# A two-layer decoder on one core: the queries of the second layer's heads are copied into a buffer with contiguous groups before the score products load them as weights

## The chip, the cores and the metric

The kernel runs on one core of a Trainium2 chip, in one launch. The metric is the device time of an execution in microseconds. Besides unprofiled runs there is one profiled execution, from which all rows below come.

## The reference

The program computes two decoder layers on `x` of 4 batches x 256 positions x 256 channels, each with a self attention, a cross attention and a feed-forward part. The part that matters here is the second layer's self attention. It is an attention between the 16 heads of one position, not between positions:

```python
def _L1_attn_ref(x, w_qkv, b_qkv, w_out, b_out):
    qkv = (x @ w_qkv.T + b_qkv).reshape(b, n, 3, H, c // H)      # H = 16, c // H = 16
    q, k, v = (qkv[:, :, 0], qkv[:, :, 1], qkv[:, :, 2])
    attn = jnp.einsum('bnhd,bngd->bnhg', q, k) / jnp.sqrt(jnp.float32(c))
    attn = jax.nn.softmax(attn, axis=-1)
    out = jnp.einsum('bnhg,bngd->bnhd', attn, v)
    out = out.transpose(0, 2, 1, 3).reshape(b, n, c)
    return out @ w_out.T + b_out
```

All of it is computed in float32.

## The kernel before

Five engines work through lists of named pieces that stand in the table `ORDERS`, one list per engine, written out by hand. Each engine executes its list strictly in that order; a piece waits on semaphores for what it needs. TensorE writes to eight banks of PSUM (`PS`), each with a pair of semaphores, full and free.

The pieces of the second layer's self attention, for batch b of 4:

- `a_mm b.g` (DVE lines 1966 and 1968, ACT lines 2482 and 2484): the projection to queries, keys and values for one batch, with the bias added on the way into `bqkv`. The SP queue writes this to a scratch tensor in HBM (`scrq`, line 738) and reads it back in another layout (line 752) into `qk4`, which is a view of the buffer `R1`. The read of queries and keys raises the semaphore `qkr b`. The even partitions hold the heads' values, the odd ones a mask constant loaded before.
- In `qk4` queries, keys and values have 1024 elements per partition each. `groups(b, part, rows)` views them as 8 groups of 128, and the elements of one group are 8 apart: `"p (x r) -> p r x", r=8`.
- `us i`, 16 units, four per batch (`unit(i)`). TensorE makes 8 products of a group of queries (the weights) with a group of keys (the moving operand), each with 32 rows of the array and 128 x 128 results, for two bands of 32 rows in turn; units with even and odd number use different halves of the rows. A product is `mm(...)` at line 849, and the profile shows it as two passes, each with a weight load (PEld) and a matmul. Then VectorE takes the negative maxima of the 8 groups (line 1980) and ScalarE the exponentials (line 2502).
- `un i`: row sums and reciprocals on VectorE (lines 1987, 1989), and their product with the probabilities on GpSimd (line 2733).
- `ut i`: eight transposes of probabilities on TensorE (`tr(...)`, line 857), copied from PSUM by VectorE (line 1996) and ScalarE. `vtr b.h`: four transposes of value groups, which are the weights there, against the identity.
- `upv i`, for odd i: the product with the values, copied by VectorE (line 2005). `ao_m b`: the output projection, added to `x` by VectorE in two steps (lines 2011, 2013).

Units 0 to 7 alternate with the transposes and projections of later batches, units 8 to 15 with the second cross attention (`xs`, `xt`, `xpv`), whose score products have 32 rows as well and contiguous operands. `xpv` is copied by VectorE at line 2045.

On TensorE the units run as three together (0 to 2), then 3, 4, 5, 6, 7 singly, 8 and 9 together, 10, 11, 12 singly, 13 and 14 together, and 15. Before the change `u_s` on TensorE waits for `qkr b` itself.

Of the kernel before, what the change touches and what calls it, by code (L numbers as in the profile page):

```python
# [52 lines left out]
def half(h):  # L53
# [30 lines left out]
    "DVE": (  # L84
# [271 lines left out]
def program(nc, D):  # L356
    ctx = ExitStack()
    with ctx:
# [3 lines left out]
        def sem(name):  # L362
            if name not in sems:
                sems[name] = ctx.enter_context(nc.semaphore(name))
            return sems[name]

        def sb(name, shape, dt=F32):
            return ctx.enter_context(nc.sbuf_tensor(name, shape, dt))
# [6 lines left out]
        def fills(name, *args):  # L375
            return [Fill(B[b], full[b], free[b], k, f) for b, k, f in P.fills[(name, *args)]]
# [22 lines left out]
        def view(R, off, *shape, parts=128):  # L399
            n = int(np.prod(shape))  # L400
            v = R[0:parts, off:off + n]
            if len(shape) == 2:
                v = v.rearrange("p (a b) -> p a b", b=shape[1])
            elif len(shape) == 3:
                v = v.rearrange("p (a b c) -> p a b c", b=shape[1], c=shape[2])
            return v
# [31 lines left out]
        fg = fgu[:, :, :].rearrange("p a b -> p (a b)")  # L438
# [85 lines left out]
        xs = r2c(256)  # L524
# [12 lines left out]
        late = sb("late", [128, 1296])[:, :]  # L537
# [83 lines left out]
        def groups(b, part, rows):  # L621

            return qk4[b % 2][rows, 1024 * part:1024 * part + 1024].rearrange("p (x r) -> p r x", r=8)

        def chunk(b, part, c):

            return qb[b % 2][:, part].rearrange("p (j c a m) -> p c j a m", j=4, a=16, m=4)[:, c]
# [5 lines left out]
        def unit(i):  # L633

            return i // 4, i % 2, i // 2 % 2

        def slot(kind, i):
            return P.slot[kind, i] % 3
# [16 lines left out]
        def held(kind, i, stage):  # L655

            n = 4 if stage == 2 else 3
            k = P.slot[kind, i]
            if k < n:
                return []  # L660
            was, j = P.items[k - n]
            return fills(STAGES[was][stage], j // 2 * 2 + 1 if stage == 2 else j)
# [184 lines left out]
        def _(e):  # L847
            def mm(out, l, r, start, stop):
                return e.matmul(out, l, r, start=start, stop=stop, skip_group_check=True)  # L849
# [9 lines left out]
            def room(u):  # L859
                if u.k:  # L860
                    e.wait_ge(u.free, u.k)
# [416 lines left out]
            def vtr(b, hf):  # L1278
                u = fill("vtr", b, hf)
                e.wait_ge(sem(f"vr{b}"), 16)  # L1280
                if b < 2:
                    e.wait_ge(sem(f"d_m4{b}"), 16)
                room(u)
                v = groups(b, 2, slice(0, 128))
                for i in range(4):
                    a = tr(u.t[:, i * 128:i * 128 + 128], v[:, 4 * hf + i])
                a.then_inc(u.full, 1)

            def spare(name, i):

                if ("spare", name, i) not in P.fills:
                    return None
                u = fill("spare", name, i)
                room(u)
                return u

            def u_s(i):
                b, jp, rh = unit(i)
                us = fills("us", i)
                e.wait_ge(sem(f"qkr{b}"), 32)  # L1300
                if b < 2:
                    e.wait_ge(sem(f"d_m4{b}"), 16)
                for u in us:
                    room(u)
                extra = spare("us", i)
                for r in range(4):
                    if extra:
                        other = slice(64 - 64 * jp, 128 - 64 * jp)
                        mm(extra.t[:, 0:128], groups(b, 0, other)[:, 4 * rh + r], groups(b, 1, other)[:, 4 * rh + r], True, True)
                    for jj in range(2):  # L1310
                        rows = slice(64 * jp + 32 * jj, 64 * jp + 32 * jj + 32)
                        a = mm(us[jj].t[:, r * 128:r * 128 + 128], groups(b, 0, rows)[:, 4 * rh + r],
                               groups(b, 1, rows)[:, 4 * rh + r], True, True)
                        if r == 3:
                            a.then_inc(us[jj].full, 1)
# [10 lines left out]
            def u_pv(i):  # L1326
                b, _, rh = unit(i)
                u = fill("upv", i)
                if i % 4 == 1:
                    w = fill("vtr", b, 1)  # L1330
                    e.wait_ge(w.free, w.k + 1)
                for w in fills("ut", i - 1) + fills("ut", i):
                    e.wait_ge(w.free, w.k + 1)
                room(u)
                for r in range(4):
                    for j in range(4):
                        a = mm(u.t[32 * j:32 * j + 32, r * 128:r * 128 + 128], va4[b % 2][:, 4 * rh + r, 32 * j:32 * j + 32],
                               PTu[slot_t("u", i - 1 + j // 2)][:, 4 * (j % 2) + r, :], True, True)
                a.then_inc(u.full, 1)
# [230 lines left out]
            def ed(q):  # L1570
# [7 lines left out]
                for h in range(2):  # L1578
# [9 lines left out]
                    "rms1": rms1, "selT": selT, "qkv": qkv_, "qkT": qkT_, "fS": fS, "fT": fT, "fO": fO, "fW": fW,  # L1588
                    "rms2": rms2, "gu": gu, "down": down, "put": put, "l1_tr": l1_tr, "a_mm": a_mm,
                    "vtr": vtr, "us": u_s, "ut": u_t, "upv": u_pv, "ao_m": ao_m, "x_kv": x_kv, "xp_tr": xp_tr, "xp_q": xp_q, "xs": x_s, "xt": x_t,  # L1590
                    "xpv": x_pv, "xe_t": xe_t, "xe_o": xe_o, "xe_m": xe_m, "rt_tr": rt_tr, "rt_g": rt_g, "rk": rk,
                    "mn": mn, "mc": mc, "ms": ms, "et": et, "eu": eu, "eh": eh, "ed": ed, "w": w}
# [6 lines left out]
        def _(e):  # L1599
# [350 lines left out]
            def a_mm(b, g):  # L1950
# [19 lines left out]
                        own.mark(a)  # L1970
                a.then_inc(u.free, 1)

            def u_s(i):
                us, m = fills("us", i), slot("u", i)
                b0 = PAIRS[m][0]
                for u in us:
                    e.wait_ge(u.full, u.f + 1)
                for w in held("u", i, 0):
                    e.wait_ge(w.free, w.k + 1)
                e.tensor_reduce(mxx[m], PS[:, b0:b0 + 2, :].rearrange("p b (g n) -> p (b g) n", g=4), X, ALU.max,  # L1980
                                negate=True).then_inc(sem("u_nm"), 1)
# [268 lines left out]
            def out():  # L2250
# [7 lines left out]
                for q in range(4):  # L2258
# [7 lines left out]
                    "x0_z": x0_z, "x0_gb": x0_gb, "x0_exp": x0_exp, "x0_add": x0_add, "x0_stat2": x0_stat2,  # L2266
                    "x0_xh2": x0_xh2, "x0_sc": x0_sc, "rest": rest, "pick": pick, "gather": gather, "rms1": rms1,
                    "qkv": qkv_, "rot": rot, "fS": fS, "fN": fN, "fO": fO, "fW": fW, "rms2": rms2, "gu": gu,
                    "down": down, "padd": padd, "l1_stat": l1_stat, "l1_xh": l1_xh, "a_mm": a_mm, "us": u_s, "un": un, "ut": u_t,
                    "upv": u_pv, "ao_m": ao_m, "xp_stat": xp_stat, "xp_xh": xp_xh,  # L2270
                    "xs": x_s, "xpv": x_pv, "xe_t": xe_t, "xe_m": xe_m, "rt_stat": rt_stat, "rt_xh": rt_xh, "rt_g": rt_g,
                    "rt_k": rt_k, "rt_p": rt_p, "mn": mn, "mc": mc, "ms": ms, "eu": eu, "eh": eh, "ed": ed,
# [636 lines left out]
```

## Time and profile before

| | us |
|---|---|
| median of 3 runs | 778.24 |
| lowest, highest | 778.17, 784.31 |
| the profiled execution | 783.2 |
| its span in the profile | 781.3 |
| TensorE busy | 678.3 |
| VectorE busy | 475.5 |
| ScalarE busy | 375.7 |
| GpSimd busy | 286.8 |

The span is what the profiler records from the first to the last instruction; the time of the execution is 1.9 us longer. A busy share is an average over stages with different limits. In a row of the timeline, `x16` is the number of instructions merged, and the brackets give the idle time before them and what ended it. PE is TensorE's matmuls, PEld its weight loads, DVE VectorE, ACT ScalarE, POOL GpSimd, SPq the DMA issues of the SP queue.

### The profile page before, as it was taken

How to read it: one execution, taken by the hardware profiler on the slowest of the kernel's cores; microseconds unless marked ns; L12 is line 12 of the kernel's file. 1: busy time of each engine (PE TensorE's matmuls, PEld its weight loads, DVE VectorE, ACT ScalarE, POOL GpSimd, SP SyncE). 2: the span in 40 equal slices, each digit the busy share in tenths (PEclk: the TensorE clock that was granted, in tenths of full speed). 3: DMA queues.
4: the chain of work that ended last, by engine and by line, in shares of the span. 5: the costliest groups of instructions: out<-in, count | busy, mean ns of one | idle time of the engine just before them, and what ended most of it. 6: DMA issues, size and time to landing. Idle time of an engine off the chain costs nothing.

```text
span 781.3 us, 15742 instructions
## 1 busy us (share of the span) xinstructions
PE 678.3 (87%) x5129; PEld 465.0 (60%) x5136; DVE 475.5 (61%) x1413; ACT 375.7 (48%) x1026; POOL 286.8 (37%) x279
## 2 busy tenths in 40 slices
PE   8989999999978998979898899998688869999950
PEld 5766777777634576767775676665544435545520
DVE  2476658888766925555674485566446445655555
ACT  2465555665610431354546646776454344655520
POOL 3044344545510001132240130144347674565651
PEclk9999999999999999988999799999589999999985
DMA  8999999200242003621200002954245666777767
GB/s 331 274 349 350 350 349 362 122 1 1 109 162 108 1 1 134 196 81 46 67 25 28 1 1 62 411 210 177 93 132 134 143 122 133 146 140 141 144 116 230
DMA packets 86077, 116.89 MB, mean 150 GB/s; under 512 B 8364, under 2 KB 77293, under 8 KB 84974
## 3 DMA queue, kind: packets, MB, share of 16 engines
q1 hardware_dynamic: 70140, 97.71, 38.4%
q0 software_dynamic: 11168, 14.75, 10.9%
q10 hardware_dynamic: 4690, 3.43, 1.6%
q8 instruction: 43, 0.70, 0.4%
q14 instruction: 36, 0.29, 0.1%
HBM read 59.82 MB, written 56.04 MB: 148 GB/s over the span
## 4 chain that ended last, share of the span: by engine, by line
PE 32%; DMA 5%; issue 4%; DVE 4%; ACT 3%; another core or an unknown queue 1%; POOL 1%; ACTq 1%; SPq 1%; POOLq 0%; DVEq 0%
PE PS L849 25%; PE PS L857 7%; DMA y<-fwd 2%; DMA y<-late,fwd 1%; ACTq L2615 1%; DMA xg<-xr,pos 1%; POOL y L2775 1%; DMA W_all<-y 1%; DVE few L1980 1%; ACT R L2502 1%; ACT ws L2284 1%; DMA xT<-xg 0%; POOL xg L2756 0%; DVE few L2033 0%
## 5 line engine op out<-in xcount | busy, mean ns | idle before, releaser
L849 PE MATMUL PS<-R 32*128 32x128 f32 (+11 forms) x1048 | 138.0, 376 | 7.8 <-ACT R L2284 1.8
L849 PE MATMUL PS<-W_all,fgu 128*64 x372 | 110.7, 444 | 10.1 <-issue 3.7
L849 PE MATMUL PS<-ws,fgu 128*64 128x352 f32 (+1 forms) x372 | 111.0, 444 | 0.5 <-issue 0.5
L849 PEld LDWEIGHTS PS<-R 32*128 32x128 f32 (+5 forms) x1048 | 86.4, 197 | 41.6 <-issue 24.8
L2284 ACT ACTIVATE R<-PS 128x512 f32<-128x512 f32 (+5 forms) x136 | 67.6, 546 | 44.6 <-PE PS L857 31.8
L857 PE MATMUL PS<-ident,R 128*128 128x128 f32 (+1 forms) x504 | 75.1, 290 | 9.7 <-POOL R L2733 3.9
L849 PEld LDWEIGHTS PS<-W_all,fgu 128*64 128x64 f32 x372 | 48.3, 138 | 57.8 <-issue 25.2
L857 PEld LDWEIGHTS PS<-ident,R 128*128 128x128 f32 (+1 forms) x504 | 58.4, 150 | 31.0 <-issue 16.9
L2284 ACT ACTIVATE ws<-W_all 128x960 f32 x62 | 58.8, 995 | 23.9 <-issue 22.6
L2733 POOL TENSOR_TENSOR R<-R 128x1024 f32<-128x1024 f32 x16 | 30.3, 1900 | 100.3 <-DVE R L1989 100.2
L2687 POOL TENSOR_TENSOR R<-R 128x512 f32<-128x512 f32 x44 | 44.9, 1041 | 56.8 <-DVE R L1716 56.8
L2677 POOL TENSOR_TENSOR rs<-rs,mh 128x1 f32<-128x1 f32 x48 | 26.8, 561 | 91.8 <-DVE rs L1617 91.5
L2775 POOL DMA_INDIRECT y<-late,fwd x30 | 46.7, 1556 | 30.1 <-DVE late L2248 16.4
L2366 ACT ACTIVATE R<-PS,R 128x256 f32<-128x256 f32 x88 | 40.4, 473 | 28.9 <-DVE R L1708 28.9
L1701 DVE TENSOR_REDUCE R<-PS 128x2 f32<-128x512 f32 x64 | 41.1, 683 | 20.9 <-PE PS L849 20.5
L849 PEld LDWEIGHTS PS<-ws,fgu 128*64 128x64 f32 x372 | 48.4, 138 | 1.7 <-issue 1.7
L2502 ACT ACTIVATE R<-PS,few 128x128 f32<-128x128 f32 x128 | 34.6, 396 | 16.8 <-DVE few L1980 16.7
L2638 ACT ACTIVATE fwd<-PS 128x176 f32<-128x176 f32 x62 | 19.5, 317 | 46.4 <-PE PS L849 29.0
L2775 POOL DMA_INDIRECT y<-fwd x20 | 31.7, 1585 | 26.4 <-DMA y<-fwd 9.7
L2756 POOL DMA_INDIRECT xg<-R x24 | 23.6, 981 | 41.8 <-DVE few L2033 27.4
L2284 ACT ACTIVATE xT<-PS 128x256 f32<-128x256 f32 (+1 forms) x32 | 13.3, 441 | 50.5 <-PE PS L857 49.1
L849 PE MATMUL PS<-negm,identb 128*128 128x512 bf16 (+1 forms) x146 | 32.9, 337 | 5.4 <-DVE fwd L2045 2.2
(342 smaller groups left out, 1543.5 us busy)
## 6 DMA issues: line engine op xcount, KB each, us to landing
xg<-zrow SPq DMA_DIRECT2D x28, 1088.0 KB, 12.4
W_all<-in_wgu SPq DMA_DIRECT2D x2, 3360.0 KB
xh<-xg SPq DMA_DIRECT2D x74, 68.0 KB
y<-zrow SPq DMA_DIRECT2D x2, 2304.0 KB, 16.1
W_all<-in_wgu SPq DMA_DIRECT2D x1, 4320.0 KB
R<-in_wqkv SPq DMA_DIRECT2D x1, 4096.0 KB, 21.2
scrq<-bqkv SPq DMA_DIRECT2D x12, 256.0 KB, 3.0
R<-scrq SPq DMA_DIRECT2D x12, 256.0 KB, 3.1
```

Of the source, the lines that this page charges most:

```text
L849: return e.matmul(out, l, r, start=start, stop=stop, skip_group_check=True)
L857: return e.transpose(out, a, ident[:, :] if idt is None else idt)
L1701: own.mark(e.tensor_reduce(mx[s][:, :, hh], us[hh].t[:, :].rearrange("p (q k) -> p q k", q=2), X, ALU.max))
L2284: return e.activation(out, a, ACT.Copy)
L2366: a = e.activation(Pr[2 * (j % 3) + hh][:, qc, :], us[hh].t[:, qc * 256:qc * 256 + 256], ACT.Exp, bias=nb[s][:, qc, hh:hh + 1], scale=SA, ...
L2502: a = e.activation(Pu[m][:, g, :], us[jj].t[:, r * 128:r * 128 + 128], ACT.Exp, bias=mxx[m][:, g:g + 1], scale=1.0)
L2638: e.activation(sg[j % 2], u.t[:, 0:176], ACT.Silu).then_inc(sem("sg"), 1)
L2677: e.tensor_tensor(v[1], v[0], mh[:, 0:1], ALU.pow).then_inc(sem("rstd"), 1)
L2687: e.tensor_tensor(p, p, rc[j % 2][:, :, hh:hh + 1].to_broadcast([128, 2, 256]), ALU.mult).then_inc(sem("norm"), 1)
L2733: e.tensor_tensor(Pu[m], Pu[m], rcu[m].rearrange("p (g o) -> p g o", o=1).to_broadcast([128, 8, 128]), ALU.mult).then_inc(sem("un"), 1)
L2756: e.indirect_dma_start(out=D["xg"][:, :], out_offset=bass.IndirectOffsetOnAxis(ap=posi[b % 2][:, i:i + 1], axis=0), in_=xr[:, i // 6, :], ...
L2775: e.indirect_dma_start(out=D[f"y{y}"][0:to, :], out_offset=bass.IndirectOffsetOnAxis(ap=toi[j % NYS][rows, :], axis=0), in_=ys[j % NYS][ro ...
```

## The change

A new piece `uq b` on VectorE copies the 8 groups of a batch's queries, on all 128 partitions, from `qk4` into a buffer in which each group's 128 elements are contiguous. It is two `tensor_copy` instructions, for 6 and for 2 groups (768 and 256 elements per partition), since the free places are two. The buffers are unused parts of `fgu` for batches 0 and 2, and of `late` for 1 and 3. TensorE no longer waits for `qkr b` but for the semaphore `uq`, which counts these copies, and loads the queries from the new buffer. The keys are read as before.

```diff
@@ ORDERS, "DVE" @@
-        "a_mm.1.2 us.0 a_mm.2.0 us.1 us.2 a_mm.2.2 un.0 un.1 un.2 ut.0 ut.1 us.3 upv.1 ut.2 un.3 us.4 "
+        "a_mm.1.2 uq.0 us.0 a_mm.2.0 us.1 us.2 a_mm.2.2 un.0 un.1 un.2 ut.0 ut.1 us.3 upv.1 ut.2 un.3 uq.1 us.4 "
...
+        qg = [view(fg, 1536, 6, 128), view(fg, 3840, 2, 128)], [view(late, 0, 6, 128), view(late, 768, 2, 128)]
+
+        def query(b, rows, g):
+
+            return qg[b % 2][g // 6][rows, g % 6]
...
             def u_s(i):
                 b, jp, rh = unit(i)
                 us = fills("us", i)
-                e.wait_ge(sem(f"qkr{b}"), 32)
-                if b < 2:
-                    e.wait_ge(sem(f"d_m4{b}"), 16)
+                e.wait_ge(sem("uq"), 2 * b + 2)
...
                     for jj in range(2):
                         rows = slice(64 * jp + 32 * jj, 64 * jp + 32 * jj + 32)
-                        a = mm(us[jj].t[:, r * 128:r * 128 + 128], groups(b, 0, rows)[:, 4 * rh + r],
+                        a = mm(us[jj].t[:, r * 128:r * 128 + 128], query(b, rows, 4 * rh + r),
                                groups(b, 1, rows)[:, 4 * rh + r], True, True)
...
+            def uq(b):
+                e.wait_ge(sem(f"qkr{b}"), 32)
+                if b < 2:
+                    e.wait_ge(sem(f"d_m4{b}"), 16)
+                q = groups(b, 0, slice(0, 128))
+                e.tensor_copy(qg[b % 2][0], q[:, 0:6]).then_inc(sem("uq"), 1)
+                e.tensor_copy(qg[b % 2][1], q[:, 6:8]).then_inc(sem("uq"), 1)
```

The other two copies stand in VectorE's list in front of `us.8` (behind `ao_m.0`) and in front of `us.12` (behind `xpv.5`).

VectorE's queue between unit 3 and unit 4, before (line 2005 is `upv.1`, 1996 `ut.2`, 1987 and 1989 `un.3`, 1980 the maxima of unit 4):

```order
L2005 COPY fwo<-PS 128x512 [waits bank2_full]
L1996 COPY R<-PS 128x512 [waits bank4_full]
L1987 TENSOR_REDUCE R<-R 128x8 [waits bank1_free,bank0_free]
L1989 RECIPROCAL R<-R 128x8 [waits dve]
L1980 TENSOR_REDUCE few<-PS 128x8 [waits bank2_free,bank3_free,bank3_full,bank2_full]
```

And after the change, with its own line numbers (1999 and 2001 are `un.3`, 1982 and 1983 `uq.1`):

```order
L2017 COPY fwo<-PS 128x512 [waits bank2_full]
L2008 COPY R<-PS 128x512 [waits bank4_full]
L1999 TENSOR_REDUCE R<-R 128x8 [waits bank1_free,bank0_free]
L2001 RECIPROCAL R<-R 128x8 [waits dve]
L1982 COPY late<-R 128x768 [waits d_m41,qkr1]
L1983 COPY late<-R 128x256
L1992 TENSOR_REDUCE few<-PS 128x8 [waits bank2_free,bank3_free,bank3_full,bank2_full]
```

The two copies have come in behind the sums of unit 3.

VectorE's queue in front of unit 8, after the change (2023 and 2025 are the two additions of `ao_m.0`, then `uq.2`, then the maxima of units 8 and 9); before, the two copies are missing and all else is the same:

```order
L2008 COPY R<-PS 128x512 [waits bank0_full]
L2023 TENSOR_TENSOR x<-PS,x 128x512 [waits bank7_full]
L2025 TENSOR_TENSOR x<-x,fgu 128x512 [waits bank7_free]
L1982 COPY fgu<-R 128x768 [waits qkr2]
L1983 COPY fgu<-R 128x256
L1992 TENSOR_REDUCE few<-PS 128x8 [waits bank4_free,bank5_free,bank5_full,bank4_full]
L1992 TENSOR_REDUCE few<-PS 128x8 [waits bank0_free,bank1_free,bank1_full,bank0_full]
```

TensorE's queue at unit 4, before (the last transposes of unit 2, then the unit):

```order
L857 MATMUL PS<-ident,R 128x128 [waits bank5_free]
L857 MATMUL PS<-ident,R 128x128 x3
L849 MATMUL PS<-R 128x128 [waits bank2_free,bank3_free,d_m41,qkr1]
L849 MATMUL PS<-R 128x128 x7
L857 MATMUL PS<-ident,xh 128x128 [waits xh_l1,bank7_free]
```

And after:

```order
L863 MATMUL PS<-ident,R 128x128 [waits bank5_free]
L863 MATMUL PS<-ident,R 128x128 x3
L855 MATMUL PS<-R,late 128x128 [waits bank3_free,bank2_free,uq]
L855 MATMUL PS<-R,late 128x128 x7
```

Nothing has moved on TensorE; the unit's first product waits for another semaphore, and its weights are in `late`. The same holds for the other fifteen units.

## Rows read from the trace of the kernel before

**Rows 1.** The page: busy time by engine; the chain that ended last, by engine

```profile
PE 678.3 (87%) x5129; PEld 465.0 (60%) x5136; DVE 475.5 (61%) x1413; ACT 375.7 (48%) x1026; POOL 286.8 (37%) x279
...
PE 32%; DMA 5%; issue 4%; DVE 4%; ACT 3%; another core or an unknown queue 1%; POOL 1%; ACTq 1%; SPq 1%; POOLq 0%; DVEq 0%
```

**Rows 2.** Busy time by stretch, 325.5 to 457.2 us (PEclk: granted clock)

```profile
325.50:457.20 131.70, 117.99 (x927) 93.34 (x928) 77.71 (x126) 69.96 (x211) 31.64 (x21) 0.88 0.15 46
```

**Rows 3.** Line 849 in unit 4: ns min/median/max, matmuls and weight loads

```profile
L849 PE MATMUL PS<-R x16: 410/416/602, 349.9 to 351.7; 32*128 32x128 f32 x16
...
L849 PEld LDWEIGHTS PS<-R x16: 308/332/333, 349.9 to 351.5; 32*128 32x128 f32 x16
```

**Rows 4.** Line 849, one unit of the cross attention, same columns

```profile
L849 PEld LDWEIGHTS PS<-R x8: 181/186/187, 408.4 to 408.7; 32*128 32x128 f32 x8
L849 PE MATMUL PS<-R x8: 270/373/377, 408.4 to 408.9; 32*128 32x128 f32 x4, 32*128 32x256 f32 x4
```

**Rows 5.** Line 857: transposes of values (x4), then of contiguous probabilities (x8)

```profile
L857 PE MATMUL PS<-ident,R x4: 274/276/347, 334.7 to 335.1; 128*128 128x128 f32 x4
...
L857 PEld LDWEIGHTS PS<-ident,R x4: 185/193/207, 334.6 to 335.0; 128*128 128x128 f32 x4
...
L857 PEld LDWEIGHTS PS<-ident,R x8: 139/140/143, 372.4 to 373.1; 128*128 128x128 f32 x8
L857 PE MATMUL PS<-ident,R x8: 272/273/329, 372.4 to 373.2; 128*128 128x128 f32 x8
```

**Rows 6.** Timeline around unit 4: start, us, engine, line, operation, [idle before]

```profile
349.73 1.21 DVE L1987 TENSOR_REDUCE R<-R 128x8 f32<-128x1024 f32 x1
...
349.87 2.28 PE L849 MATMUL PS<-R 32*128 32x128 f32 x16
...
350.97 0.20 DVE L1989 RECIPROCAL R<-R 128x8 f32<-128x8 f32 x1
351.26 1.90 POOL L2733 TENSOR_TENSOR R<-R 128x1024 f32<-128x1024 f32 x1 [9.67 <-DVE R L1989]
```

**Rows 7.** Timeline around unit 8

```profile
377.79 1.09 PE L857 MATMUL PS<-ident,R 128*128 128x128 f32 x8 [1.36 <-POOL R L2733]
...
380.54 3.44 PE L849 MATMUL PS<-R 32*128 32x128 f32 x32
...
381.38 0.69 DVE L2013 TENSOR_TENSOR x<-x,fgu 128x512 f32<-128x512 f32 x1
```

**Rows 8.** Timeline around unit 12

```profile
434.70 0.42 DVE L2045 COPY R<-PS 128x256 f32<-128x256 f32 x1 [3.37 <-PE PS L849]
...
435.23 2.61 PE L849 MATMUL PS<-R 32*128 32x128 f32 x18
...
438.21 3.44 PE L849 MATMUL PS<-R 32*128 32x128 f32 x32
```

**Rows 9.** Timeline around unit 0, and DMA issues there (us to landing)

```profile
318.25 1.16 SPq L752 DMA_DIRECT2D R<-scrq  x2
...
325.54 4.60 PE L849 MATMUL PS<-R 32*128 32x128 f32 x48
...
327.97 1.23 DVE L1980 TENSOR_REDUCE few<-PS 128x8 f32<-128x1024 f32 x1 [6.71 <-PE PS L849]
...
R<-scrq SPq DMA_DIRECT2D x4, 256.0 KB, 3.0
```

**Rows 10.** Lines 1646, 1996 and 2045 of VectorE: ns min/median/max

```profile
L1646 DVE CAST cqs0h<-R x2: 426/426/426, 18.2 to 97.8; 128x512 fp32r<-128x512 f32 x2
...
L1996 DVE COPY R<-PS x12: 637/681/692, 339.5 to 463.3; 128x512 f32<-128x512 f32 x12
...
L2045 DVE COPY R<-PS x8: 414/424/425, 419.1 to 526.5; 128x256 f32<-128x256 f32 x8
```

**Rows 11.** Busy time by stretch, two at the lower clock (0.50)

```profile
353.40:360.10 6.70, 6.70 (x25) 5.40 (x24) 1.69 (x4) 2.26 (x9) 0.00 (x0) 0.50 0.00 0
...
438.80:448.90 10.10, 8.19 (x48) 6.57 (x45) 6.54 (x12) 6.89 (x25) 3.77 (x2) 0.50 0.00 0
```

More of the change, by code:

```diff
@@ L1308, in u_s @@
                         other = slice(64 - 64 * jp, 128 - 64 * jp)
-                        mm(extra.t[:, 0:128], groups(b, 0, other)[:, 4 * rh + r], groups(b, 1, other)[:, 4 * rh + r], True, True)
+                        mm(extra.t[:, 0:128], query(b, other, 4 * rh + r), groups(b, 1, other)[:, 4 * rh + r], True, True)
                     for jj in range(2):
                         rows = slice(64 * jp + 32 * jj, 64 * jp + 32 * jj + 32)
-                        a = mm(us[jj].t[:, r * 128:r * 128 + 128], groups(b, 0, rows)[:, 4 * rh + r],
+                        a = mm(us[jj].t[:, r * 128:r * 128 + 128], query(b, rows, 4 * rh + r),
                                groups(b, 1, rows)[:, 4 * rh + r], True, True)
@@ L2268, in _ @@
                     "qkv": qkv_, "rot": rot, "fS": fS, "fN": fN, "fO": fO, "fW": fW, "rms2": rms2, "gu": gu,
-                    "down": down, "padd": padd, "l1_stat": l1_stat, "l1_xh": l1_xh, "a_mm": a_mm, "us": u_s, "un": un, "ut": u_t,
+                    "down": down, "padd": padd, "l1_stat": l1_stat, "l1_xh": l1_xh, "a_mm": a_mm, "uq": uq, "us": u_s, "un": un, "ut": u_t,
                     "upv": u_pv, "ao_m": ao_m, "xp_stat": xp_stat, "xp_xh": xp_xh,
```

4 rows, old and new, of the table ORDERS are left out of this document.

## The prediction

> **What bounds the kernel now.** I read the page first, then the stretch in which the second layer's heads are computed, then single units of work in it, and at last the rows around each place where the change puts a wait. TensorE is busy for 87% of the span and carries most of the chain that ended last; VectorE carries little of it [rows 1]. In the stretch from 325.5 to 457.2 us, which holds all 16 units of score products, TensorE is busy 118.0 of 131.7 us and VectorE 77.7 [rows 2]. So time taken off TensorE's score products comes off the span, and a wait put in front of them is added to it, while VectorE has room as long as nobody waits for it.
>
> A unit is 8 score products of 32 rows. Each is two passes in the trace, so a unit shows 16 loads and 16 matmuls, and the two groups of 32 rows work side by side: eight steps. Both operands are read with a step of eight elements. In such a unit a load takes 308 to 333 ns and a matmul 410 to 602 [rows 3]. The cross attention's products have the same 32 rows and 128 columns, with both operands contiguous: loads 181 to 187 ns, matmuls from 270 ns [rows 4]. A whole unit takes 2.28 us [rows 6]: the first pass 0.60 and seven steps of (2.28 - 0.60)/7 = 0.240 us. With contiguous operands a step of 128 columns is 0.109 us: eight transposes take 1.09 us [rows 7], the first 0.329 [rows 5].
>
> The question is whose step of eight costs this, since the change mends the weights alone. Three rows answer. The last matmul of a unit has no load beside it and still takes 410 ns [rows 3] against 270 [rows 4], so 140 ns more come from the keys that stream through. The first pass takes 602 ns [rows 3], and the contiguous one is some 372 (the median of 373 in [rows 4]): of the 230 between them the load explains 308 - 181 = 127, the keys the other 103. And the transposes of the values load weights with that step against a contiguous identity: loads 193 instead of 140 ns, yet the matmul's median is 276 instead of 273 [rows 5]. A slow load behind a running stream costs next to nothing; a slow stream costs its full length.
>
> **What the change takes away.** The load becomes one of about 184 ns. Where a unit starts from an empty array, the first load is exposed: 127 ns less. The 16 units make 12 such starts: one run of three units (4.60 us, [rows 9]), one pair of 3.44 us [rows 7] and a second like it later, and nine single ones. That is 12 x 0.127 = 1.5 us. In the steps behind it the stream of keys stays. It takes 0.24 us if the step is the stream alone, and about 2 x 0.109 = 0.218 if part of the step was waiting for the load, so each step gains 0 to 0.022. The steps: 9 x 7 in the single units, (4.60 - 0.60)/0.24 = 17 in the three, 2 x (3.44 - 0.60)/0.24 = 24 in the pairs, 104 together: 0 to 2.3 us. I take half, 1.2. The gain is 2.7 us, bounds 1.5 and 3.8.
>
> **What the change adds.** Per batch VectorE copies 768 and 256 elements per partition. The trace shows no copy between buffers at such a step, so I bound it [rows 10]. From PSUM, 512 elements take 0.681 us and 256 take 0.424: 1.00 ns per element and 0.167 fixed, hence 0.938 + 0.424 = 1.36 us. The cast from buffer to buffer takes 0.426 for 512, 0.506 ns per element: 0.556 + 0.297 = 0.85. If the step doubles the read as it does for TensorE, 2.0 ns per element: 1.71 + 0.68 = 2.39. I take 1.36, the nearest rows by operation; ends 0.85 and 2.39. For the hand-over to the next engine I add 0.1 us, after GpSimd's 351.26 behind VectorE's 350.97 + 0.20 [rows 6].
>
> Four times 1.36 us of VectorE's time would be hidden, if the copies stood early in its queue. They don't: each stands directly in front of the first unit of its batch, behind whatever is queued there, and TensorE works in order.
> - Batch 0 (uq.0): VectorE is idle for 6.71 us up to 327.97, from 321.3. The reads of the scratch tensor that TensorE needs are issued by 318.25 + 1.16 and land in 3.0, by about 322.4; the copies end near 323.8, and unit 0 starts at 325.54 [rows 9]. Nothing, with 1.7 us to spare (0.7 at the slow copy).
> - Batch 1 (uq.1): unit 4 starts at 349.87. VectorE is then in the row sums of unit 3 (349.73, 1.21 us, and the reciprocal to 351.17) [rows 6]. Before, unit 4 didn't need them. Now: 351.17 + 1.36 + 0.1 = 352.63. Late by 2.76 (2.25 to 3.79).
> - Batch 2 (uq.2): unit 8 starts at 380.54, straight behind the output projection of batch 0. VectorE's two additions for that projection run behind it, the second to 381.38 + 0.69 = 382.07 [rows 7]; the copies are behind them. 382.07 + 1.36 + 0.1 = 383.53. Late by 2.99 (2.48 to 4.02).
> - Batch 3 (uq.3): unit 12 starts at 435.23, and VectorE ends a copy from PSUM at 434.70 + 0.42 = 435.12 [rows 8]. 435.12 + 1.46 = 436.58. Late by 1.35 (0.84 to 2.38).
>
> Queued on TensorE behind each waiting unit are the next unit, transposes and projections; ScalarE waits for the unit's maxima, GpSimd for the sums after it. The other engines are idle at these places, and there is no spare work in front. The waits sum to 7.1 us (5.6 to 10.2).
>
> **The clock.** TensorE's granted clock in this stretch is 0.88 on average [rows 2]. Behind units 4 and 5 it falls to the half level, 1.2 GHz, for 6.7 us, and during units 13 and 14 for 10.1 [rows 11]. Both follow units of 32 rows. Three more gaps of up to 3 us can set such a stretch or shift one onto denser work. At worst half of its length is lost, 3.4 us for one as long as the first. A unit itself does not feel it: the second pair keeps its 3.44 us [rows 8], though the clock is 0.50 from 438.8 us on [rows 11]. I add 1 us; the ends, chosen from that, are a shorter such stretch less, -2, and a little more than a long one on top, +4.
>
> **The sum.** -2.7 + 7.1 + 1.0 = +5.4 us. The profiled execution took 783.2 us, with a span of 781.3, so it would come to 788.6. It is one of the slower kind: the median of the runs is 778.24, and one of the three shows 784.31. From the median the same sum gives 783.6. Low end: -3.8 + 5.6 - 2 = -0.2, 778; high end: -1.5 + 10.2 + 4 = +12.7, 791.
>
> **Rivals.**
> - The weights were the bound after all, and the keys stream free: each step falls from 0.240 to 0.109. 104 x 0.131 + 1.5 = 15.1 us less, against 7.1 of waits and no clock term: 778.24 - 8.0 = 770.2, faster. For it speaks that loads are the longest in this very unit; against it the 410 ns of the matmul without a load beside it. 6%.
> - The waits are absorbed: TensorE is held up elsewhere soon after, so that the same time passes anyway, as by 1.36 us at 377.79, where it waits for GpSimd [rows 7]. Against it: that wait hangs on the unit before, which is late as well. Then the result is the gain alone, with a microsecond of waits left: 776.5. 14%.
> - Copies and GpSimd collide, and the copies read slowly: slower than forecast. uq.1 is released at the same moment as GpSimd's product of 1.90 us [rows 6]. If the second copy has to stand behind it, the wait of batch 1 grows by about 1.0 us; with the slow copy three waits grow by 3.1 together: 783.6 + 4.1 = 787.7. It decides from a copy of about 1.9 us per batch. 20%. The Trainium skill, VectorE: DVE Perf Modes, section on the 2x_2P mode, lets a one-source copy within SBUF take both read ports, and SBUF — State Buffer, section on its two sides, makes the shared pair an exclusive lock against GpSimd. By these the copies would take 0.85 us and collide at batch 1 alone, 783.6 - 1.5 + 1.0 = 783.1; no row here shows the lock.
>
> The forecast itself has 60%. A change under 1% (7.8 us) is about what a measurement of this kernel can't tell from none. Faster by over 1% is below 770.5: half of the first rival and little else, 4%. Slower by over 1% is above 786.0: a third of the forecast's own spread and most of the last rival, 33%. The rest, 63%.
>
> **What would show it.** Right: loads of the units near 184 ns instead of 332, but matmuls still above 380 and a unit of about 2.0 to 2.2 us; TensorE idle for 2 to 3 us in front of units 4 and 8 and 1 to 2 in front of unit 12, released by the copy; none in front of unit 0; copies of about 0.94 and 0.42 us. Wrong: a unit of 1.3 us (the keys are free), copies over 1.2 us, or TensorE's idle time before other work falling by as much as these waits add.

## The result, and the profile after

| | before | after |
|---|---|---|
| median of the runs, us | 778.20 (777.25 to 784.31, 4 runs) | 790.49 (786.36 to 791.29, 4 runs) |
| ratio to before, 95% interval | | 1.0132 (1.0079 to 1.0185) |
| profiled execution / its span, us | 783.2 / 781.3 | 790.31 / 788.4 |
| mean granted clock in it | 0.940 | 0.926 |

The change makes the kernel slower by 1.3%: 12 us by the medians, 10 by the means. The forecast was 783.6, with 778 to 791 as its range. Some executions of a kernel are slower, at a lower clock; ratios here leave these out, medians and means count them (of e3_keys seven in ten were of that kind).

The page of after, busy time by engine and the chain that ended last, against [rows 1]:

```profile
PE 678.6 (86%) x5136; PEld 461.9 (59%) x5136; DVE 482.3 (61%) x1421; ACT 375.5 (48%) x1026; POOL 287.7 (36%) x279
...
PE 30%; DMA 4%; DVE 3%; issue 3%; ACT 1%; POOL 1%; SPq 1%; ACTq 0%; POOLq 0%; DVEq 0%
```

TensorE is as busy as before and the span longer: it waits more (seven of its matmuls are missing from the trace of before). VectorE has 8 more instructions, the copies, and 6.8 us more of busy time. The stretch from the start of unit 0 to the end of unit 15, busy time by engine (length, PE, PEld, DVE, ACT, POOL, granted clock), against [rows 2]:

```profile
323.70:467.30 143.60, 122.83 (x928) 93.80 (x928) 82.53 (x132) 69.97 (x211) 32.17 (x21) 0.81 0.14 42
```

The same work takes 143.6 us where it took 131.7. Of the 11.9 us, TensorE's idle time is 20.8 - 13.7 = 7.1. Its busy time is 4.8 up with the same instructions, and that is the odd part: the units themselves are shorter. The clock is 0.81 instead of 0.88. This is one execution of each, and the two spans differ by 7.1 us only: unit 0 starts 1.8 us earlier in after, and what follows unit 15 takes 3.0 us less.

Unit 4 in after, ns min/median/max of its weight loads and matmuls, against [rows 3]:

```profile
L855 PEld LDWEIGHTS PS<-R,late x16: 281/307/328, 354.5 to 356.1; 32*128 32x128 f32 x16
L855 PE MATMUL PS<-R,late x16: 406/412/575, 354.5 to 356.4; 32*128 32x128 f32 x16
```

The weights come from the new buffer (late), contiguous, and the matmul's median hardly moves. The first pass is 27 ns shorter, and the loads behind the slow stream of keys are recorded at 307, not at the 184 that I had expected.

The timeline of TensorE, the units' own rows in after (start, length, [idle before]), against [rows 6 to 9]:

```profile
323.78 4.13 PE L855 MATMUL PS<-R,fgu 32*128 32x128 f32 x48
340.71 2.21 PE L855 MATMUL PS<-R,fgu 32*128 32x128 f32 x16
354.52 2.23 PE L855 MATMUL PS<-R,late 32*128 32x128 f32 x16 [4.03 <-DVE late L1983]
357.31 2.23 PE L855 MATMUL PS<-R,late 32*128 32x128 f32 x16
370.32 2.11 PE L855 MATMUL PS<-R,late 32*128 32x128 f32 x16
...
387.28 3.14 PE L855 MATMUL PS<-R,fgu 32*128 32x128 f32 x32 [2.57 <-DVE fgu L1983]
...
444.33 2.11 PE L855 MATMUL PS<-R,late 32*128 32x128 f32 x16 [1.01 <-DVE late L1983]
447.40 3.33 PE L855 MATMUL PS<-R,late 32*128 32x128 f32 x32
```

There are the three waits, 4.03 + 2.57 + 1.01 = 7.6 us, all for the second copy, and none in front of unit 0. The units: the three together 4.13 instead of 4.60, the pairs 3.14 and 3.33 instead of 3.44, three single ones at 2.21 to 2.23 and six at 2.11 instead of 2.28. That is 0.47 + 0.30 + 0.11 + 1.2 = 2.1 us less. So TensorE's other work in the stretch takes 4.8 + 2.1 = 6.9 us more than before.

Around unit 4, all engines (VectorE, GpSimd), against [rows 6]; then the copies by line, min/median/max:

```profile
350.29 1.21 DVE L1999 TENSOR_REDUCE R<-R 128x8 f32<-128x1024 f32 x1
...
351.54 0.20 DVE L2001 RECIPROCAL R<-R 128x8 f32<-128x8 f32 x1
351.65 0.81 DVE L1982 COPY late<-R 128x768 f32<-128x768 f32 x1
351.82 2.41 POOL L2745 TENSOR_TENSOR R<-R 128x1024 f32<-128x1024 f32 x1 [11.30 <-DVE R L2001]
352.38 2.09 DVE L1983 COPY late<-R 128x256 f32<-128x256 f32 x1
```

```profile
L1982 DVE COPY fgu<-R x2: 846/856/866, 319.5 to 386.1; 128x768 f32<-128x768 f32 x2
L1982 DVE COPY late<-R x2: 810/828/847, 351.7 to 443.1; 128x768 f32<-128x768 f32 x2
...
L1983 DVE COPY fgu<-R x2: 377/382/388, 320.3 to 386.8; 128x256 f32<-128x256 f32 x2
L1983 DVE COPY late<-R x2: 389/1240/2090, 352.4 to 443.9; 128x256 f32<-128x256 f32 x2
```

The copies take 0.81 to 0.87 and 0.38 to 0.39 us, 1.24 a batch, except batch 1's second: 2.09. GpSimd's product is issued during the first copy and takes 2.41 instead of 1.90 [rows 6], ending at 354.23. The second copy ends at 354.47, 0.24 us behind it. Each seems to have stood until the other was done: the product's 1.90 us behind the first copy's end (352.46) gives 354.36, and the second copy's 0.38 behind the product's end gives 354.61, both within 0.14 us of the trace.

### The profile page after: what moved, and what is told of

The parts are those of the page before. It is cut to its first block and busy times, and to the rows that moved or that the text cites. A ratio compares the mean times of both kernels' runs of the same rounds, so it can differ in the third digit from the quotient of the medians.

```text
span 788.4 us, 15751 instructions
## 1 busy us (share of the span) xinstructions
PE 678.6 (86%) x5136; PEld 461.9 (59%) x5136; DVE 482.3 (61%) x1421; ACT 375.5 (48%) x1026; POOL 287.7 (36%) x279
## 5 line engine op out<-in xcount | busy, mean ns | idle before, releaser
L855 PE MATMUL PS<-R 128*64 128x256 f32 (+12 forms) x792 | 105.6, 354 | 7.7 <-DVE R L2120 2.1
L863 PE MATMUL PS<-ident,R 128*128 128x128 f32 (+1 forms) x504 | 77.8, 297 | 10.0 <-POOL R L2745 3.5
L855 PEld LDWEIGHTS PS<-R 128*64 128x64 f32 (+7 forms) x792 | 57.4, 152 | 38.5 <-issue 20.2
L863 PEld LDWEIGHTS PS<-ident,R 128*128 128x128 f32 (+1 forms) x504 | 60.7, 153 | 32.5 <-issue 18.9
L1705 DVE TENSOR_REDUCE R<-PS 128x2 f32<-128x512 f32 x64 | 41.1, 684 | 20.8 <-PE PS L855 20.5
```

Of the source, the lines that this page charges most:

```text
L863: return e.transpose(out, a, ident[:, :] if idt is None else idt)
L1705: own.mark(e.tensor_reduce(mx[s][:, :, hh], us[hh].t[:, :].rearrange("p (q k) -> p q k", q=2), X, ALU.max))
```

## The experiments

The theory: TensorE, the engine of the score products, pays for the waits, since the copies stand late in VectorE's queue; the contiguous weights gain little, since the keys still stream with the old step. The rivals: the weights' gain is there and the waits cost more; or the copies themselves cost, waited for or not.

### Which operand bounds a step

Three kernels without copies and waits, made from the kernel before, in which TensorE reads dense blocks of 128 columns instead of the groups: e2_weights for the weights, e3_keys for the keys, e4_both for both (their score products multiply other numbers). The edit of e4_both:

```diff
-  a = mm(us[jj].t[:, r * 128:r * 128 + 128], groups(b, 0, rows)[:, 4 * rh + r],
-         groups(b, 1, rows)[:, 4 * rh + r], True, True)
+  a = mm(us[jj].t[:, r * 128:r * 128 + 128], dense(b, 0, rows, 4 * rh + r),
+         dense(b, 1, rows, 4 * rh + r), True, True)
```

> The kernel before with no copy and no new wait; the score products load as weights 128 contiguous elements of the same rows instead of every eighth, which are other numbers of the queries, so the scores are not the reference's. It is the pure gain of contiguous weights. Theory 1, the keys' stream bounds a step: a unit goes from 2.28 to 2.0 to 2.2 us, steps 0.218 to 0.24, kernel 1.5 to 3.8 us faster than before. Rival, the weights bound it: steps 0.109, a unit near 1.3 us, 13 to 15 us faster.

Measured: 779.41 us, ratio 1.0033 (0.9996 to 1.0069): no gain. The units are 2.11 to 2.24 us as theory 1 had it, but its 1.5 to 3.8 us did not come.

> The kernel before with the keys read as 128 contiguous elements and the weights still every eighth; the keys are other numbers, so the scores are not the reference's. Theory 1 says that a load of every eighth element takes as long as such a stream: the steps stay at 0.21 to 0.24 and the kernel gains 0 to 3 us. If the keys alone were the bound: steps near 0.13 or less, units near 1.3 us, 10 to 13 us faster.

Measured: 784.63 us, ratio 0.996 (0.989 to 1.004): no gain that can be told. The ratio rests on three executions; the mean of all ten is 4.2 us above the kernel before's. The units are 2.17 to 2.28 us.

> The kernel before with both operands of the score products read as 128 contiguous elements, no copy and no wait; both are other numbers, so the scores are not the reference's. Theory 1: loads of 184 ns, matmuls of 272, steps of 0.109, a unit of 1.1 to 1.3 us; 12 to 15 us faster than before, less what other waits and the clock take back. If something else than the step of eight bounds these products: steps stay above 0.2 and it gains under 4 us.

Measured: 767.64 us, ratio 0.982 (0.974 to 0.990). The kernel before has 779.18 beside it: 11.5 us by the medians and 14 by the ratio, where 12 to 15 were expected. Each edit by itself gains nothing, both together do. A unit's rows in e2_weights, then e3_keys, then e4_both:

```profile
L853 PEld LDWEIGHTS PS<-R x16: 283/306/333, 353.4 to 355.0; 32*128 32x128 f32 x16
L853 PE MATMUL PS<-R x16: 406/411/577, 353.4 to 355.3; 32*128 32x128 f32 x16
```

```profile
L853 PEld LDWEIGHTS PS<-R x16: 307/330/335, 351.7 to 353.3; 32*128 32x128 f32 x16
L853 PE MATMUL PS<-R x16: 339/397/599, 351.7 to 353.4; 32*128 32x128 f32 x16
```

```profile
L853 PEld LDWEIGHTS PS<-R x15: 181/187/187, 350.5 to 351.3; 32*128 32x128 f32 x15
L853 PE MATMUL PS<-R x13: 270/270/372, 350.5 to 351.3; 32*128 32x128 f32 x13
```

With either operand on the old step, loads stay near 300 ns and matmuls near 400. With both dense they are 187 and 270, and a unit takes 1.16 us. So a step is about as long as the slower of the two, and 0.02 us longer where both are slow. The forecast's reading of the keys was right, but "a slow load behind a running stream costs next to nothing" was not: with dense keys the load is the bound. The row that it came from [rows 5] has a load of 193 ns beside a matmul of 276, shorter than its stream; here the load of 330 is longer than the stream of 270.

### What the waits cost

e1_early is the changed kernel with three of the copies earlier in VectorE's order:

```diff
-  ... ut.0 ut.1 us.3 upv.1 ut.2 un.3 uq.1 us.4 ... ut.6 ao_m.0 uq.2 us.8 ... xs.7 xpv.5 uq.3 us.12
+  ... ut.0 ut.1 uq.1 us.3 upv.1 ut.2 un.3 us.4 ... ut.6 uq.2 ao_m.0 us.8 ... xs.7 uq.3 xpv.5 us.12
```

> The changed kernel with the copies of batches 1 to 3 moved forward in VectorE's queue: batch 1 in front of the maxima of unit 3, batch 2 in front of the first addition of the output projection of batch 0, batch 3 in front of VectorE's last copy from PSUM before unit 12. Theory 1, the place of the copies costs the time: TensorE no longer waits for them in front of units 4, 8 and 12 (idle there under 0.6 us each), and the kernel takes 775 to 779 us, 11 to 15 less than the changed one. Theory 2, the copies themselves disturb (VectorE's added time, GpSimd, the clock): it stays at 785 to 791.

Measured: 779.77 us, ratio 1.0018 (0.9976 to 1.0059), 0.8 us above theory 1's range. The loss is gone, and with it all three waits. Units 4, 8 and 9, and 12 in its timeline, none with idle time ahead:

```profile
353.25 2.21 PE L855 MATMUL PS<-R,late 32*128 32x128 f32 x16
...
383.42 3.12 PE L855 MATMUL PS<-R,fgu 32*128 32x128 f32 x32
...
439.27 2.11 PE L855 MATMUL PS<-R,late 32*128 32x128 f32 x16
```

e6_waits_old_weights keeps the copies and the waits of the change, and reads the weights as before:

```diff
-  a = mm(us[jj].t[:, r * 128:r * 128 + 128], query(b, rows, 4 * rh + r),
+  a = mm(us[jj].t[:, r * 128:r * 128 + 128], groups(b, 0, rows)[:, 4 * rh + r],
```

> The changed kernel with its copies and its waits for them, but TensorE loads the weights from the old interleaved layout; no value differs. Theory 1 (the loss is the three waits, and the contiguous weights gain next to nothing, as e2_weights showed): 787 to 793 us, as the changed kernel or up to 2 us above it. Rival (the contiguous weights do gain 2.7 us as predicted, and the waits cost more than predicted): 3 us or more above the changed kernel, 793 to 796 us. Second rival (reading weights from the buffers late and fgu is itself slow): 784 us or less.

Measured: 789.15 us, ratio 1.013 (1.0082 to 1.0179). The three waits stand in its trace, and they make the loss without any new layout being read:

```profile
352.73 2.29 PE L855 MATMUL PS<-R 32*128 32x128 f32 x16 [4.06 <-DVE late L1983]
...
385.42 3.44 PE L855 MATMUL PS<-R 32*128 32x128 f32 x32 [2.57 <-DVE fgu L1983]
...
442.77 2.83 PE L855 MATMUL PS<-R 32*128 32x128 f32 x18 [1.02 <-DVE late L1983]
```

e7_copies_no_wait is that kernel with TensorE's wait put back from the copies to the reads:

```diff
-  e.wait_ge(sem("uq"), 2 * b + 2)
+  e.wait_ge(sem(f"qkr{b}"), 32)
+  if b < 2:
+      e.wait_ge(sem(f"d_m4{b}"), 16)
```

> The changed kernel's copies stand where they are, but TensorE neither reads them nor waits for them. Theory 1 (a copy costs only as something TensorE waits for; VectorE has room): 776 to 781 us, with TensorE idle under 1 us before units 4, 8 and 12. Rival (the copies delay VectorE's own chain and collide with GpSimd, which costs whether or not TensorE waits): 784 to 790 us.

Measured: 779.19 us, ratio 0.998 (0.994 to 1.001). The collision is in its trace too (VectorE and GpSimd around unit 4):

```profile
354.02 0.81 DVE L1984 COPY late<-R 128x768 f32<-128x768 f32 x1
354.18 2.41 POOL L2747 TENSOR_TENSOR R<-R 128x1024 f32<-128x1024 f32 x1 [12.13 <-DVE R L2003]
...
354.75 2.09 DVE L1985 COPY late<-R 128x256 f32<-128x256 f32 x1
```

The same 2.41 and 2.09, and no cost: TensorE doesn't wait for them. So the copies and their collision cost only through TensorE's wait.

e8_batch1_early moves batch 1's copies alone, e11_batches12_early those of batches 1 and 2, to the places of e1_early.

> The changed kernel with batch 1's copies alone moved from behind un.3 to ahead of us.3 on VectorE. Theory 1 (each wait is paid by itself; batch 1's, with its collision with GpSimd, is the dearest, 4.5 us of the 9 that e1_early won back): 783 to 787 us. Rival (the waits are not independent, the time won before unit 4 is lost again before unit 8, or the collision moves along): 788 to 791 us.

Measured: 784.50 us, ratio 1.0062 (1.003 to 1.0095).

> The changed kernel with batch 1's copies ahead of us.3 and batch 2's ahead of ao_m.0; batch 3's stay where the change has them. With e8_batch1_early and e1_early this gives the price of each wait. Theory 1 (batch 2's wait costs 3 us, batch 3's 1.4 us, as predicted): 780 to 782 us, ratio about 1.002 to 1.004. Rival (only batch 1's wait costs, or the later ones are absorbed by work that waits anyway): the same as e8_batch1_early, 783 to 786 us, ratio about 1.006.

Measured: 782.15 us, ratio 1.0052 (1.0023 to 1.008). By the traces each move takes away its own wait and leaves the others: e8 keeps 2.58 and 1.02 us, e11 keeps 1.01. By the ratios batch 1's wait is worth 0.7 to 0.9%, some 6 us, against 4.03 in the trace; each ratio is uncertain by 0.3 to 0.5%. How the rest divides between the other two lies within the intervals and under the clock, below. Theory 1's 780 to 782 and its ratio were both just missed by e11, and so were the rival's 783 to 786. The moved copies can meet GpSimd elsewhere. In e8, VectorE and GpSimd before unit 3's maxima:

```profile
336.21 3.77 POOL L2745 TENSOR_TENSOR R<-R 128x1024 f32<-128x1024 f32 x2
...
339.46 1.23 DVE L1982 COPY late<-R 128x768 f32<-128x768 f32 x1
340.61 0.38 DVE L1983 COPY late<-R 128x256 f32<-128x256 f32 x1
```

The first copy is issued 0.52 us before GpSimd is done (339.98) and takes 1.23 us instead of some 0.83.

### The rest goes with the clock

The waits of 7.6 us less the 2.1 of the shorter units are 5.5 of the 12 us. One profile each doesn't settle the rest. The stretch from unit 0 to unit 15 in e7_copies_no_wait, then e12_keys_in_runs and e3_keys (e12 stands below):

```profile
325.40:459.80 134.40, 121.66 (x928) 95.84 (x928) 82.28 (x132) 70.23 (x211) 32.19 (x21) 0.85 0.14 43
```

```profile
325.40:459.80 134.40, 120.12 (x928) 95.23 (x927) 77.76 (x126) 70.57 (x215) 31.67 (x21) 0.86 0.15 46
```

```profile
324.30:464.70 140.40, 127.65 (x928) 101.66 (x928) 77.90 (x126) 70.30 (x211) 31.63 (x21) 0.81 0.14 43
```

The last two have units of the same length and no added wait, and differ by 6.0 us, at clocks of 0.86 and 0.81. Against e7, which has the copies but no waits, e6 and e10 with the waits take 7.0 us more from unit 0 to unit 15: 141.3 and 141.2 instead of 134.3.

Each execution comes with its mean granted clock. Over 169 executions of the kernels here (the changed one, all twelve runs, and the kernel before beside them) a straight line through each kernel's own executions, with one slope for all, falls by 0.45 us for each 0.001 of clock; the correlation is -0.81. The slope is 0.49, 0.45 and 0.36 on the three chips, and an execution lies some 2 us off the line.

> The changed kernel itself, once more, on one chip with e10_waits_again and with more executions than the first measurement's four, each with its mean granted clock. Over the executions of the runs so far the time falls by 0.47 us for each 0.001 of mean clock. Theory A (at an equal clock the change costs what the waits less the gain come to, 4 to 5 us, and the rest of the 12 us is the clock, 0.923 against 0.935): ratio to before 1.010 to 1.015, mean clock 0.928 or lower, and 4 to 5 us over before once both are brought to one clock. Rival B (the low clock of the first four executions was chance): mean clock 0.930 or higher and a ratio of 1.005 to 1.009.

Measured: 790.43 us, ratio 1.0147 (1.0115 to 1.018), mean clock 0.924 against 0.937 for the kernel before beside it. The ratio and the clock are as theory A had them; at one clock it is 6.1 us over before, where 4 to 5 were expected.

> The kernel of e6_waits_old_weights (copies and waits in place, weights still read from the old layout), beside the changed kernel on one chip. The difference of the two is what the contiguous weights gain. Theory A (they gain what the steps say, 2 to 3 us at an equal clock, and the engine that works more densely is given a lower clock, which takes about as much back): no more than 2 us apart in time, 3 us apart at one clock, the changed kernel's mean clock lower by 0.003 to 0.007. Rival (the contiguous weights gain nothing at all): equal times and equal clocks.

Measured: 786.79 us, ratio 1.0102 (1.0068 to 1.0135), mean clock 0.934. On one chip the changed kernel is 3.6 us slower (95% interval 1.4 to 5.7) than the one that differs only in reading the old, slower weights, and its clock is lower by 0.010; theory A had 2 us and 0.007 at most, and the rival, equal times and clocks, is further off. Brought to one clock it is 0.9 us faster by the slope of 0.45, and equal by that chip's own 0.36. The same stretch, unit 0 to unit 15, in e10_waits_again (compare with after, above):

```profile
325.10:466.40 141.30, 120.78 (x928) 95.06 (x928) 82.72 (x132) 69.95 (x211) 32.16 (x21) 0.84 0.14 42
```

Idle 20.5 us, as in after (20.8), and busy 2.8 over before, where after is 4.8 over with shorter units.

e12_keys_in_runs shortens a step from the other side. ScalarE writes the keys in another order, so that a group's keys lie in 8 runs of 16 elements. The edit, cut to its core:

```diff
+  if part == 1:
+      return v.rearrange("p (s r x) -> p r s x", s=8, r=8)
   return v.rearrange("p (x r) -> p r x", r=8)
...
+  return qb[b % 2][:, part].rearrange("p (j a m c h) -> p c a j m h", j=4, a=2, m=4, c=2)[:, c]
...
+  mk4[:, 1024:2048] = mk4[:, 1024:2048].reshape(16, 8, 16, 8).transpose(0, 1, 3, 2).reshape(16, 1024)
```

> The kernel before with only the keys stored in runs of 16 elements as in e5_both_early; the queries are not copied and TensorE loads its weights from the old layout. Theory 1 (the old load of 308 ns then bounds a step): units of 2.0 to 2.2 us at full clock and 777 to 783 us. Rival (the keys' stream alone is the bound and the load hides behind it): units of 1.1 to 1.3 us and 766 to 770 us.

Measured: 787.66 us, ratio 1.0106 (1.007 to 1.0141), mean clock 0.924. The units are 2.17 to 2.28 us as theory 1 had it (the load is the bound again, 307/330/333), but the time missed its 777 to 783. No wait was added here; at one clock it is 1.4 us above before. ScalarE's eight additional instructions (1034 for 1026) can't be told from the clock here; e5_both_early below has them too and is fast.

Means of all executions; "step" is a step of a unit at full clock, "at one clock" the difference to before once both are brought to one clock with the slope above:

| kernel | step, us | clock, kernel / before beside it | mean minus before, us | at one clock, us |
|---|---|---|---|---|
| e7_copies_no_wait | 0.24 | 0.9339 / 0.9325 | -1.4 | -0.8 |
| e6_waits_old_weights | 0.24 | 0.9305 / 0.9325 | +8.4 | +7.5 |
| e10_waits_again | 0.24 | 0.9342 / 0.9372 | +8.3 | +6.9 |
| e9_changed_again | 0.22 | 0.9243 / 0.9372 | +11.9 | +6.1 |
| e8_batch1_early | 0.22 | 0.9303 / 0.9325 | +3.8 | +2.8 |
| e11_batches12_early | 0.22 | 0.9253 / 0.9372 | +3.6 | -1.8 |
| e1_early | 0.22 | 0.9309 / 0.9356 | +1.4 | -0.7 |
| e2_weights | 0.22 | 0.9316 / 0.9356 | +0.5 | -1.3 |
| e3_keys | 0.22 | 0.9284 / 0.9356 | +4.2 | +1.0 |
| e12_keys_in_runs | 0.22 | 0.9240 / 0.9372 | +7.4 | +1.4 |
| e4_both | 0.11 | 0.9423 / 0.9356 | -12.5 | -9.5 |
| e5_both_early | 0.11 | 0.9400 / 0.9325 | -11.8 | -8.4 |

The last column is uncertain by about 2 us, and by more where the clocks are far apart: e11 comes out below before with a wait of 1.01 us still in it. All seven kernels with a step of 0.22 us have a lower clock than the kernel before beside them, by 0.002 to 0.013. On the chip with 0.9372, three of them come to 0.924 or 0.925, and the one with a step of 0.24, which has the waits, to 0.934. On the chip with 0.9325 the two can't be told apart: e8 (0.22) has 0.9303 and e6 (0.24) 0.9305. The kernels with 0.11 are above before. That the lower clock costs time is read from the scatter of executions, and no run set the clock by itself. Whether steps of 0.22 us bring it about, and why on one chip more than on another, stays open.

### A version that beats both

If both operands count, the keys have to be mended too, and copying them would double VectorE's work. e5_both_early has e1_early's early copies for the queries and e12_keys_in_runs's order for the keys, which costs no copy.

> Queries are copied early as in e1_early; keys need no copy: ScalarE writes layer 1's keys (two instructions of 128 columns per half instead of one of 256) so that after the round trip through DRAM each group's 128 columns lie in 8 runs of 16 elements, and the mask's key part is stored in that order. Theory 1 (a step is the longer of the load and the keys' stream, and only both at once shorten it, as e4_both showed; early copies cost nothing): units of 1.1 us at full clock as in e4_both, 765 to 772 us. Rival (the keys' stream is only fast when all 128 columns are contiguous; runs of 16 read like the old layout): units stay at 2.2 us, matmuls above 380 ns, and 777 to 783 us as e1_early.

Measured: 767.57 us, ratio 0.9869 (0.9819 to 0.992): faster than the kernel before by 1.3%, and within theory 1's 765 to 772. Unit 4 in it, with no wait ahead of it, and the stretch from unit 0 to unit 15:

```profile
L866 PEld LDWEIGHTS PS<-R,late x16: 181/187/187, 350.3 to 351.0; 32*128 32x128 f32 x16
L866 PE MATMUL PS<-R,late x16: 270/270/372, 350.3 to 351.1; 32*128 32x128 f32 x16
```

```profile
325.60:447.70 122.10, 104.91 (x928) 81.17 (x928) 81.50 (x132) 70.69 (x215) 31.65 (x21) 0.87 0.16 50
```

122.1 us instead of 131.7. It isn't free of collisions: the first copy of batch 2 is issued at 372.12, during GpSimd's product (371.13, 1.90 us), takes 1.62 us instead of 0.85, and TensorE waits 0.60 us for the copies in front of unit 8. Keys in runs of 16 stream like dense ones: 270 ns a matmul, where keys with a step of eight take 411 or 412 beside contiguous weights (e2_weights, after). The Trainium skill, Advanced Engine Details and Errata, section on Memory Cachelines, gives SBUF lines of 16 bytes and a penalty where every access meets another line: the old step meets a new one at each element, the runs at each fourth. Both traces agree with it.

## Why the prediction was right or wrong

The range held, by 0.5 us at its upper end, the sign and the bound were right, and the time was 7 us too low: 783.6 against 790.5, beyond the 1% line to which I had given 33%. By its steps:

- **The bound.** Right: TensorE's score products and what stands in front of them set this stretch; copies on VectorE that nobody waits for are free (e7).
- **Whose step of eight it is.** Right in its result: mending the weights alone leaves a step at 0.22 us. "Loads near 184 ns" was wrong; they are 281 to 328 behind the slow stream. My reason, that the slow load costs next to nothing, was wrong: load and stream bound a step equally (e3, e4, e12).
- **The gain, -2.7.** By the units' rows 2.1 us, inside my 1.5 to 3.8. In time no run shows it: e2 has the weights' gain alone and a ratio of 1.0033, and e9 is 3.6 us slower than e10. Only at one clock does some of it appear, 0.9 us on one chip and 1.7 over all (7.2 us over before for e6 and e10 together, 5.5 for the ten executions of the changed kernel), and that is within its uncertainty.
- **The copies.** I took 1.36 us a batch; without the collision they were 1.22 to 1.25 in after, between the cast's 0.85 and the 1.36, nearer the upper.
- **The waits, +7.1.** Measured 7.6: unit 4 2.76 forecast, 4.03 measured; unit 8 2.99 and 2.57; unit 12 1.35 and 1.01; unit 0 none, as forecast. The last two are smaller since the copies are shorter, each is recorded from before the end of the one ahead (in batch 2 they end at 387.23, 1.07 us behind the addition), and TensorE starts 0.05 us behind them where I added 0.1. The stretch is 7.0 us longer with them (e6 and e10 against e7), and e6 and e10 are 6.9 to 7.5 us over before at one clock.
- **The collision.** I had it as a rival at 20%, with 1.0 us on batch 1. It happened in every kernel that kept the copies there: the second copy 2.09 instead of 0.39 us, 1.7 more, of which the same savings hid a part (the wait grew by 1.27). That copy is over the 1.2 us that I had named as a sign of being wrong. The other half of that rival, slow copies, did not happen, and neither did the copies of 0.85 us that I had worked out beside the lock. The Trainium skill's SBUF — State Buffer, section on its two sides, has an exclusive lock on the shared ports: by that rule the later of two waits to the end of the earlier. The traces agree to within 0.14 us, twice in a row in after and once more in e8 (a copy of 0.85 us behind 339.98 gives 340.83; the trace has 340.69).
- **The clock, +1 (-2 to +4).** This is the term that was too small. I judged it from the length of single stretches at half clock, with the three new waits as the cause. Instead the mean clock over the whole execution fell from 0.937 to 0.924 on one chip, worth 5.8 us by the slope (4.6 by that chip's own), and in the two profiled executions TensorE's other work in the stretch grew by 6.9. e6 and e10 have the same waits and lose 0.002 to 0.003 of clock, about 1 us: that was my term. On that chip the rest came with the contiguous weights, which I had booked as pure gain: net of it they cost 3.6 us more than the old ones (e9 against e10). What lowers the clock is not shown.
- **The sum.** By the rows 7.6 for the waits less 2.1 for the units, so 5.5 against my 4.4. By the means that chip shows 11.9, which leaves 6.4 where I had 1.0. The slope gives the clock 4.6 to 5.8 of it.
- **The rivals.** Absorbed waits: no, the moved copies won the loss back, and in after TensorE's idle time grew by 7.1 us of the 7.6. Keys free: no, unit 2.11 instead of 1.3 us.

That the sum fell inside the range is in part luck: two terms were too small, the collision left out and the clock, and the high end held them since it had room for slow copies that did not come.

## What to carry to other kernels

A copy made for TensorE has to stand early in the copying engine's queue: here its 1.24 us cost nothing ahead of time in e1_early and 1.0 to 4.0 us when it stood right in front of its reader. Here a matmul's step was about as long as the slower of its load and its stream; mend both, and look first for a producer that can write the better order, before paying for a copy. And a result that the waits and durations don't add up to should be set beside the granted clock of every execution, not of one profile.

## What the runs showed of the hardware

- Either operand of a 32-row fp32 product with a step of eight elements makes a step of 0.22 us, both 0.24, neither 0.11.
- The recorded length of a load depends on what streams beside it: the same contiguous load shows 187 ns beside dense keys and 307 beside the old ones.
- VectorE's fp32 copy within SBUF that reads with a step of eight takes 0.38 us for 256 elements and 0.81 to 0.87 for 768, some 0.9 ns per element; issued during GpSimd's product it took 2.09, and GpSimd's product, issued during the copy, 2.41 instead of 1.90.
- Time falls by 0.45 us per 0.001 of mean clock from one execution to the next of the same kernel (0.36 to 0.49 by chip). On one chip three kernels with steps of 0.22 us ran at a mean clock of 0.924 or 0.925, one with 0.24 and the kernel before at 0.934 and 0.937; on another a kernel with 0.22 and one with 0.24 had 0.9303 and 0.9305.
